# Transposes of the first norm moved, a zero fill shared with ScalarE, fillers taken out of attention 0

## The chip, the cores and the metric

The kernel runs on the eight cores of one Trainium2 chip. Each core takes one batch element and runs the whole network on it; the cores exchange nothing. The metric is the device time in microseconds of the slowest core. A core has five engines that work from queues of their own and wait for one another by semaphores: TensorE (PE in the rows, with its weight loads as PEld), VectorE (DVE), ScalarE (ACT), GpSimd (POOL) and SyncE (SP), which only starts transfers. The kernel's fillers are matmuls on a tile of zeros whose results nobody reads.

## The reference

Two transformer layers on x of shape (8, 256, 256). A modulation of the conditioning gives each layer six vectors, two shifts, two scales and two gates:

```
mod = (silu(c) @ wmod).reshape(8, 6, 1, -1)
sa, ca, ga, sb, cb, gb = mod
h = layernorm(x) * (1 + ca) + sa
x = x + ga * attention_0(h)      # 16 heads of 16, rope on half of each head
h = layernorm(x) * (1 + cb) + sb
x = x + gb * experts(h)          # 16 experts, the best 6 of each token
# layer 1, in the same form:
#   x = x + ga * attention_1(h)  # 16 heads, differential, causal, group norm
#   x = x + gb * ffn(h)          # gate, up and down, inner size 1024
```

A gate has its size raised to at least 0.25. Inputs and output are float32. In the experts and the feed-forward a float32 operand is split into a rounded part (hi) and the rest (lo).

## The kernel before, in words

There is no scheduler: each engine's program is written out by hand in the order in which it runs, and every dependence is a wait for a count of a semaphore. So an instruction that waits holds up all that stand behind it on its engine.

One core's work, in the order of time: load x, the conditioning and the modulation's columns; first norm; QKV of attention 0; attention 0; norm; router and experts (22 tiles of 128 rows); norm; attention 1; norm; feed-forward (8 tiles).

**The start.** SyncE starts the loads in this order: the conditioning, the columns of wmod for the shift (mo0a.columns_in), those for the scale (scale_in), then the QKV weights. ScalarE starts the load of x and of the constants, computes Silu of the conditioning (line 1671), loads the table for Ln and Exp (line 1672), and takes part in the norm: Ln and Exp of the variance give rstd (lines 254 and 257). VectorE clears c.warm (line 1773), sets c.eps, clears the two halves of k_pad that no key is written to (line 1777), and then runs the norm: statistics (236), moments (240), and x normalised, called xn (245). TensorE runs 14 fillers on c.warm, then the modulation: modulation_tensor (line 153) with j in 0, 1 gives the two columns of the shift, and with j in 2, 3 those of the scale; each column is two matmuls, and each matmul of float32 is two passes, so that a half of the modulation shows as x8. norm_tensor (265) transposes xn, four transposes. VectorE copies the columns out as shift and scale (lines 163 and 164, which wait for both halves), and h = xn * scale + shift is made in two halves, one on ScalarE (272) and one on VectorE (279). Both wait for scale, shift and the transposes:

```
def norm_scalar(a, c, s):
    a.wait_ge(s.mo.sems.mod_ready, 2 * (s.i + 1))
    a.wait_ge(s.sems.turned, s.i + 1)
```

Then TensorE projects QKV (308) from h.

**Attention 0.** For each of 16 heads TensorE makes scores by rows (549, for the maxima) and by keys (583), ScalarE the exponentials (670), and in groups of four heads TensorE weighs the values (595). For each group VectorE copies the sums out (707), ScalarE takes Ln and Exp(-1) of them (674 and 679), VectorE scales the output (714), and TensorE projects it (608) with weights that GpSimd has multiplied by the gate (495). The group's projections add up in two PSUM banks; the last one, project(GROUPS - 1), releases the residual add on VectorE (474), first half first. keep_clock (line 107) is the function that issues fillers.

The tile k_pad is read first by the rows of attention 0, ahead of which TensorE waits for pads_set.

Of the kernel before, what the change touches and what calls it, by code (L numbers as in the profile page):

```python
# [21 lines left out]
F32 = mybir.dt.float32  # L22
# [8 lines left out]
P = 128  # L31
T, D = 256, 256
BT = T // P
KD = D // P
# [69 lines left out]
def keep_clock(pe, c, bank, count):  # L104

    for _ in range(count):
        pe.matmul(c.ps[:, bank, :], c.warm[:, 0:P], c.warm[:, :], start=True, stop=True)  # L107
# [141 lines left out]
def norm_scalar_rstd(a, c, s):  # L249

    sems, i = s.sems, s.i
    for t in range(BT):
        a.wait_ge(sems.moments_done, BT * i + t + 1)
        a.activation(c.log_var[:, t:t + 1], c.moments[:, t, 1:2], ACT.Ln, bias=c.eps[:, 0:1]).then_inc(sems.logged, 1)
    for t in range(BT):
        a.wait_ge(sems.logged, BT * i + t + 1)
        a.activation(c.rstd[:, t:t + 1], c.log_var[:, t:t + 1], ACT.Exp, scale=-0.5).then_inc(sems.rstd_done, 1)
# [261 lines left out]
def key0_bank(h):  # L519
    return 1 - h % 2 if h < LATE0 else (4, 5, 0, 1)[(h - LATE0) % 4]  # L520
# [20 lines left out]
def attention0_tensor(pe, c, q, o, mo, next_mo):  # L541
    ps = c.ps

    def rows(h):


        wait_from_one(pe, o.max_done, h - 2)
        for qt in range(BT):
            mm = pe.matmul(ps[:, row0_bank(h), qt * T:(qt + 1) * T], c.q_rows[:, h // 2, qt * P:(qt + 1) * P],  # L549
                           c.k_pad[h % 2][:, h // 2, :], start=(qt == 0), stop=(qt == BT - 1), skip_group_check=True)  # L550
        mm.then_inc(o.scores_done, 1)

    def turn_maxima(g):

        pe.wait_ge(o.max_done, PER_GROUP * (g + 1))

        wait_from_one(pe, o.max_placed, 2 * g)
        for qt in range(BT):
            mm = pe.transpose(ps[0:HEADS, 6, qt * P:(qt + 1) * P], c.maxima[g][:, qt, :], c.ident)
        for qt in range(BT if g in SHARED else 0):  # L560
            mm = pe.matmul(ps[64:64 + HEADS, 6, qt * P:(qt + 1) * P], c.maxima[g][:, qt, :], c.ident,
                           start=(qt == 0), stop=(qt == BT - 1), skip_group_check=True)
        mm.then_inc(o.max_turned, 1)

    def keys(h):

        if h % PER_GROUP == 0:
            pe.wait_ge(o.max_placed, 2 * (h // PER_GROUP + 1))

        if h < LATE0:  # L570
            wait_from_one(pe, o.exp_done, h - 1)
            if h == 0:

                pe.wait_ge(o.max_done, 6)
            if h == 1:

                pe.wait_ge(next_mo.sems.mod_ready, 2 * (next_mo.i + 1))
        elif h < LATE0 + 2:
            pe.wait_ge(o.max_done, HEADS)
        else:  # L580
            pe.wait_ge(o.exp_done, h - 3)
        for kt in range(BT):
            mm = pe.matmul(ps[:, key0_bank(h), kt * T:(kt + 1) * T], c.k_pad[h % 2][:, h // 2, kt * P:(kt + 1) * P],  # L583
                           c.q_rows[:, h // 2, :], start=(kt == 0), stop=(kt == BT - 1), skip_group_check=True)
        mm.then_inc(o.keyed_done, 1)

    def values(g, tiles=range(BT)):

        pe.wait_ge(o.exp_done, PER_GROUP * (g + 1))

        wait_from_one(pe, o.scaled, g - 1)
        for kt in tiles:
            for j in range(PER_GROUP):
                h = PER_GROUP * g + j
                mm = pe.matmul(ps[VT * j:VT * (j + 1), 2 + g % 2, 0:T], q.v[:, kt, h, :],  # L595
                               c.probs[:, h % 8, kt * T:(kt + 1) * T], start=(kt == 0), stop=(kt == BT - 1),
                               skip_group_check=True)
        if BT - 1 in tiles:
            mm.then_inc(o.o_done, 1)

    def project(g):
        pe.wait_ge(o.scaled, g + 1)
        pe.wait_ge(o.wo_gated, g + 1)
        if g == 0:

            pe.wait_ge(o.max_placed, 2 * GROUPS)
        for t in range(BT):
            mm = pe.matmul(ps[:, y0_bank(t), 0:D], c.o[:, g, t * P:(t + 1) * P], c.wo[:, g, :],  # L608
                           start=(g == 0), stop=(g == GROUPS - 1), skip_group_check=True)
            if g == GROUPS - 1:  # L610
                mm.then_inc(o.y_done, 1)

    wait_rows(pe, q, 4)

    pe.wait_ge(q.v_copied, BT)
    for h in range(ROWS_AHEAD0):
        rows(h)
        if h < 2:
            qkv_tensor_turn(pe, c, q, 6 + h, 7 + h)
        elif h < 2 + 2 * KD:  # L620
            modulation_tensor(pe, c, next_mo, h - 2, h - 1)
        else:
            keep_clock(pe, c, 7, 1)
        if h == PER_GROUP:

            wait_rows(pe, q, len(q.plan))
            turn_maxima(0)
    for h in range(HEADS):
        if h < LATE0:
            keys(h)  # L630
        if h in TURN_AT:
            turn_maxima(1 + TURN_AT.index(h))
        if h == LATE0 - 1:
            keys(h + 1)
        if LATE0 <= h + 1 and h + 2 < HEADS:
            keys(h + 2)
        if h + ROWS_AHEAD0 < HEADS:
            rows(h + ROWS_AHEAD0)
        if h in VALUES_AT:
            g, kt = divmod(VALUES_AT.index(h), BT)  # L640
            values(g, (kt,))
        if h in (2, 3):
            gate_tensor(pe, c, mo, h - 2, h - 1)
        if h == PROJECT_AT:
            project(0)

            pe.wait_ge(o.exp_done, HEADS - 3)
    keep_clock(pe, c, key0_bank(HEADS - 4), 3)
    values(GROUPS - 1)
    for g in range(1, GROUPS - 1):  # L650
        project(g)
    keep_clock(pe, c, key0_bank(HEADS - 4), 2)
    project(GROUPS - 1)


# [805 lines left out]
def program(nc, args):  # L1461
    with ExitStack() as stack:
# [160 lines left out]
        @block.tensor  # L1623
        def _(pe):
            pe.wait_ge(warm_set, 1)
            keep_clock(pe, c, 7, 14)
            pe.wait_ge(cond_silu_done, 1)
            modulation_tensor(pe, c, mo0a, 0, KD)
            keep_clock(pe, c, 7, 2)
            modulation_tensor(pe, c, mo0a, KD, 2 * KD)  # L1630
            pe.wait_ge(consts_in, 16)
            norm_tensor(pe, c, norm0a)
            keep_clock(pe, c, 7, 2)
            qkv_tensor_project(pe, c, q0)
            qkv_tensor_turn(pe, c, q0, 0, 6)
            pe.wait_ge(pads_set, 2)
            pe.wait_ge(fills, FILLS)
            attention0_tensor(pe, c, q0, o0, mo0a, mo0b)

            keep_clock(pe, c, 2, 4)  # L1640
            pe.wait_ge(o0.x_added, BT)
            gate_tensor(pe, c, mo0b)
            norm_tensor(pe, c, norm0b)
            keep_clock(pe, c, 2, 4)
            router_tensor(pe, c, r, norm0b)
            pe.wait_ge(c.which_done, 1)
            mlp_tensor(pe, c, moe, lambda: router_tensor_turn(pe, c, r))

            keep_clock(pe, c, 2, 1)
            gate_tensor(pe, c, mo1a)  # L1650
            modulation_tensor(pe, c, mo1a)
            keep_clock(pe, c, 2, 2)
            norm_tensor(pe, c, norm1a)
            keep_clock(pe, c, 2, 4)
            qkv_tensor_project(pe, c, q1)
            qkv_tensor_turn(pe, c, q1, 0, len(q1.plan))
            pe.wait_ge(bf_done, 2)
            attention1_tensor(pe, c, q1, o1, mo1b)

            keep_clock(pe, c, 2, 4)  # L1660
            norm_tensor(pe, c, norm1b)
            gate_tensor(pe, c, mo1b)
            keep_clock(pe, c, 2, 2)
            mlp_tensor(pe, c, ffn, None)

        @block.scalar
        def _(a):
            a.dma_start(c.x[:], args.x).then_inc(x_in, 16)
            a.dma_start(c.consts[:, 0:C_FIRST], args.consts[:, 0:C_FIRST]).then_inc(consts_in, 16)
            a.wait_ge(cond_in, 16)  # L1670
            a.activation(flat(c.cond_silu), flat(c.cond), ACT.Silu).then_inc(cond_silu_done, 1)
            a.preload_act_table_set("natural_log_exp_and_others")
            a.wait_ge(eps_set, 1)
            norm_scalar_rstd(a, c, norm0a)
            norm_scalar(a, c, norm0a)
            for t in range(BT):
                qkv_scalar_plain(a, c, q0, t)
# [94 lines left out]
        def _(v):  # L1772
            v.memset(c.warm[:], 0.0).then_inc(warm_set, 1)  # L1773
            v.memset(c.eps[:], EPS).then_inc(eps_set, 1)
            for half in range(2):
                other = slice(64 * (1 - half), 64 * (1 - half) + 64)
                v.memset(c.k_pad[half][other, :, :].bitcast(F32), 0.0).then_inc(pads_set, 1)
            norm_vector(v, c, norm0a, lambda t: v.wait_ge(x_in, 16))
            modulation_vector(v, c, mo0a)
            norm_vector_h(v, c, norm0a)  # L1780
# [154 lines left out]
```

## Time and profile before

| what | value |
|---|---|
| time, three runs | 191.03 us median (190.74 to 191.07) |
| time of the profiled execution | 191.0 us |
| its span, first to last instruction of the slowest core (core 3) | 188.9 us |
| spans of cores 0 to 7 | 188.6, 187.9, 188.0, 188.9, 188.6, 187.7, 188.8, 187.8 us |
| TensorE busy | 174.3 us, 92% of the span |
| VectorE, ScalarE, GpSimd busy | 64%, 56%, 49% |
| the chain that ended last, by engine | TensorE 71%, VectorE 9%, ScalarE 7%, DMA 5%, issue 4% |

A busy share says little here, since the stages have different limits; a change at one place is read from the chain of waits and the timeline of that place. The profile is one execution. The time is that of the slowest core, and in this kernel the cores share no work, so each core's timeline is a case of its own: they run the same instructions on transfers that land at different times. A transfer that lands late on one core moves all that follows there.

### The profile page before, as it was taken

To read this page: it belongs to the slowest core of one execution; us is meant where nothing else is said; L and a number is where in the kernel's file an instruction comes from. 1 tells how busy PE (TensorE), PEld (TensorE's weight loads), DVE (VectorE), ACT (ScalarE), POOL (GpSimd) and SP (SyncE) were. 2 spreads that over 40 slices of the span, in tenths; PEclk is the share of its full clock that TensorE was granted. 3 is DMA by queue.
4 is the path that set the end of the run, shared out by engine and by line. 5 is a ranking of instruction groups with operands and counts; after the bars stand their busy time and mean duration, and the time that the engine had idled before them with its cause. 6 is when DMAs were issued, how large, how long until landed. Compare 5 with 4: busy or idle time off the path is not lost.

```text
span 188.9 us, 3917 instructions; the slowest of 8 cores (187.7 to 188.9 us)
## 1 busy us (share of the span) xinstructions
PE 174.3 (92%) x1386; PEld 138.3 (73%) x1386; DVE 120.7 (64%) x308; ACT 106.3 (56%) x232; POOL 93.5 (49%) x97
## 2 busy tenths in 40 slices
PE   7798999899799999999999997798999888999992
PEld 2355896456499999999998786565665555789982
DVE  5528896743767666555555899798664566655543
ACT  4327968692358666666666318915666873254340
POOL 8821992079408888888884045492366740000000
PEclk9999999999999999999999999999999999999999
DMA  4799642002502699889998000000000000000001
GB/s 112 206 304 309 208 142 71 3 2 83 149 18 68 156 253 257 249 234 265 266 272 251 25 0 0 3 2 2 1 5 1 4 2 0 3 0 0 3 0 56
DMA packets 9458, 18.82 MB, mean 100 GB/s; under 512 B 1440, under 2 KB 4288, under 8 KB 9440
## 3 DMA queue, kind: packets, MB, share of 16 engines
q1 hardware_dynamic: 9152, 18.24, 34.3%
q10 hardware_dynamic: 288, 0.34, 0.5%
q8 instruction: 11, 0.18, 0.4%
q14 instruction: 7, 0.06, 0.1%
HBM read 18.28 MB, written 0.26 MB: 98 GB/s over the span
## 4 chain that ended last, share of the span: by engine, by line
PE 71%; DVE 9%; ACT 7%; DMA 5%; issue 4%; SPq 1%; POOL 1%; DVEq 0%; ACTq 0%; POOLq 0%
PE ps L827 21%; PE ps L868 10%; PE ps L1178 5%; DMA wmod<-in_wmod 4%; PE ps L107 3%; PE ps L153 3%; PE ps L595 2%; PE ps L1167 2%; PE ps L308 2%; PE ps L583 2%; PE ps L549 2%; PE ps L608 2%; PE ps L1128 2%; PE ps L1211 2%; PE ps L434 2%
## 5 line engine op out<-in xcount | busy, mean ns | idle before, releaser
L767 POOL TENSOR_TENSOR w_lo<-w_raw,w_hi 128x768 fp32r<-128x768 f32 x30 | 55.3, 1849 | 25.6 <-ACT w_hi L759 17.3
L827 PE MATMUL ps<-q_rows,w_hi 128*128 128x256 f32 x240 | 44.5, 284 | 0.0
L827 PEld LDWEIGHTS ps<-q_rows,w_hi 128*128 128x128 f32 x240 | 37.4, 192 | 0.4 <-issue 0.4
L827 PE MATMUL ps<-q_rows,w_lo 128*128 128x256 f32 x120 | 33.7, 283 | 0.0
L868 PE MATMUL ps<-w_hi,q_rows 128*128 128x256 f32 x120 | 26.2, 285 | 0.5 <-DVE q_rows L912 0.5
L759 ACT ACTIVATE w_hi<-w_raw 128x768 fp32r<-128x768 f32 x24 | 20.0, 844 | 9.3 <-PE ps L868 9.3
L827 PEld LDWEIGHTS ps<-q_rows,w_lo 128*128 128x128 f32 x120 | 23.0, 192 | 0.0
L868 PEld LDWEIGHTS ps<-w_hi,q_rows 128*128 128x128 f32 x120 | 20.7, 191 | 0.9 <-DVE q_rows L912 0.9
L904 DVE TENSOR_TENSOR ps<-probs,ps 128x256 f32<-128x256 f32 x22 | 9.4, 429 | 17.9 <-PE ps L857 17.8
L107 PE MATMUL ps<-warm 128*128 128x512 bf16 x58 | 18.6, 420 | 1.3 <-DVE warm L1773 1.3
L1438 POOL TENSOR_SCALAR_AFFINE_SELECT probs<-probs 128x256 f32<-128x256 f32 (+1 forms) x24 | 11.7, 490 | 13.5 <-ACT probs L1281 13.4
L880 ACT ACTIVATE probs<-ps 128x256 f32<-128x256 f32 x30 | 11.5, 384 | 11.7 <-PE ps L827 11.7
L899 DVE TENSOR_TENSOR probs<-probs,ps 128x256 f32<-128x256 f32 x30 | 12.6, 420 | 7.9 <-ACT probs L880 6.3
L1281 ACT ACTIVATE probs<-ps 128x512 f32<-128x512 f32 x24 | 13.7, 584 | 6.1 <-PE ps L1167 5.4
L868 PE MATMUL ps<-w_lo,q_rows 128*128 128x256 f32 x60 | 17.0, 283 | 0.0
L700 DVE TENSOR_REDUCE maxima<-ps 128x2 f32<-128x512 f32 x16 | 10.5, 689 | 2.3 <-PE ps L549 2.2
L1333 DVE TENSOR_REDUCE unit_maxima<-ps 128x2 f32<-128x512 f32 x16 | 10.4, 685 | 2.0 <-PE ps L1130 1.6
L868 PEld LDWEIGHTS ps<-w_lo,q_rows 128*128 128x128 f32 x60 | 11.5, 192 | 0.0
L308 PE MATMUL ps<-w_attn,h 128*128 128x256 f32 (+2 forms) x48 | 10.9, 383 | 0.3 <-ACT h L272 0.3
L670 ACT ACTIVATE probs<-ps 128x512 f32<-128x512 f32 x16 | 9.0, 593 | 3.3 <-PE ps L583 3.2
L107 PEld LDWEIGHTS ps<-warm 128*128 128x128 bf16 x58 | 6.1, 109 | 6.1 <-issue 2.5
L308 PEld LDWEIGHTS ps<-w_attn,h 128*128 128x128 f32 x48 | 7.9, 190 | 3.6 <-issue 1.9
(179 smaller groups left out, 353.1 us busy)
## 6 DMA issues: line engine op xcount, KB each, us to landing
w_raw<-in_w_tiles SPq DMA_DIRECT2D x30, 384.0 KB, 5.0
wmod<-in_wmod SPq DMA_DIRECT2D x8, 256.0 KB, 5.7
w_attn<-in_w_attn SPq DMA_DIRECT2D x4, 320.0 KB, 6.0
w_attn<-in_w_attn SPq DMA_DIRECT2D x2, 512.0 KB, 10.1
wmod<-in_wmod SPq DMA_DIRECT2D x1, 1024.0 KB, 11.0
x_tokens<-in_x ACTq DMA_DIRECT2D x1, 256.0 KB, 3.4
w_attn<-in_w_attn SPq DMA_DIRECT2D x1, 256.0 KB, 8.4
q_rows<-max_rows SPq DMA_DIRECT2D x16, 2.0 KB
```

What stands on the lines that cost most here:

```text
L107: pe.matmul(c.ps[:, bank, :], c.warm[:, 0:P], c.warm[:, :], start=True, stop=True)
L308: mm = pe.matmul(c.ps[:, bank, at:at + hi - lo], c.h[:, k, t * P:(t + 1) * P], c.w_qkv[:, k, lo:hi], start=(k == 0), stop=(k == KD - 1))
L700: v.tensor_reduce(c.maxima[h // PER_GROUP][:, :, h:h + 1], ps[:, row0_bank(h), :].rearrange("p (q k) -> p q k", q=BT), AX.X, ALU.max).then ...
L759: eng.activation(w.hi[t % W_SLOTS][:], w.raw[:, t % RAW_SLOTS, :], ACT.Copy).then_inc(w.hi_done, 1)
L767: g.tensor_tensor(w.lo[t % W_SLOTS][:], w.raw[:, t % RAW_SLOTS, :], w.hi[t % W_SLOTS][:].bitcast(F32), ALU.subtract)\
L827: mm = pe.matmul(c.ps[:, up_bank(n), part * T:(part + 1) * T], a[:, at:at + P], b[:, k, :], start=(first and e == 0), stop=(last and e == ...
L868: mm = pe.matmul(c.ps[:, y_bank(t), 0:D], a[:, n % 2, t * P:(t + 1) * P], b[:, 2 * KD * P:], start=(n == m.first and e == 0), stop=(n == m ...
L880: a.activation(c.silu[:, n % 2, :], c.ps[:, up_bank(n), 0:T], ACT.Silu).then_inc(m.sems.silu_done, 1)
L899: v.tensor_tensor(c.act[:, n % 2, :], c.silu[:, n % 2, :], c.ps[:, up_bank(n), T:2 * T], ALU.mult)\
L1281: a.activation(c.probs[:, m % PROB_SLOTS, :], ps[:, key_bank(m), :], ACT.Exp, scale=SCALE).then_inc(o.exp_done, 1)
L1333: v.tensor_reduce(o.maxima[p][:, 1, i:4:2], by_half(bank), AX.X, ALU.max).then_inc(o.max_done, 1)
L1438: g_.affine_select(out=at, in_=at, compare_op=ALU.is_ge, fill=0.0, base=0, pattern=[[0, count], [1, P]], channel_multiplier=-1).then_inc(o ...
```

## The change

Three edits, and one that follows from the second.

On TensorE the four transposes of the first norm, with the wait for the constants, move from behind the scale half of the modulation to a place ahead of it and of the two fillers before it. Two fillers still stand before the scale half, and two before the QKV projection.

The zero fill of k_pad is shared: VectorE keeps one of its two memsets, and ScalarE clears the other half in four pieces of 64x512, copies from c.warm. The first stands ahead of Silu, the other three between rstd and h. TensorE's wait for pads_set asks for five pieces in place of two.

At the end of attention 0, three fillers with a wait for the 13th exponential, and two fillers ahead of the last projection, are gone.

```diff
@@ attention0_tensor
         if h == PROJECT_AT:
             project(0)
-
-            pe.wait_ge(o.exp_done, HEADS - 3)
-    keep_clock(pe, c, key0_bank(HEADS - 4), 3)
     values(GROUPS - 1)
     for g in range(1, GROUPS - 1):
         project(g)
-    keep_clock(pe, c, key0_bank(HEADS - 4), 2)
     project(GROUPS - 1)
@@ block.tensor
             modulation_tensor(pe, c, mo0a, 0, KD)
-            keep_clock(pe, c, 7, 2)
-            modulation_tensor(pe, c, mo0a, KD, 2 * KD)
             pe.wait_ge(consts_in, 16)
             norm_tensor(pe, c, norm0a)
             keep_clock(pe, c, 7, 2)
+            modulation_tensor(pe, c, mo0a, KD, 2 * KD)
+            keep_clock(pe, c, 7, 2)
             qkv_tensor_project(pe, c, q0)
             qkv_tensor_turn(pe, c, q0, 0, 6)
-            pe.wait_ge(pads_set, 2)
+            pe.wait_ge(pads_set, 5)
@@ block.scalar
             a.dma_start(c.consts[:, 0:C_FIRST], args.consts[:, 0:C_FIRST]).then_inc(consts_in, 16)
+
+            def clear_pad(piece):
+                a.activation(c.k_pad[1][0:64, 2 * piece:2 * piece + 2, :], c.warm[0:64, :].rearrange("p (j n) -> p j n", j=2),
+                             ACT.Copy).then_inc(pads_set, 1)
+
+            a.wait_ge(warm_set, 1)
+            clear_pad(0)
             a.wait_ge(cond_in, 16)
             a.activation(flat(c.cond_silu), flat(c.cond), ACT.Silu).then_inc(cond_silu_done, 1)
             a.preload_act_table_set("natural_log_exp_and_others")
             a.wait_ge(eps_set, 1)
             norm_scalar_rstd(a, c, norm0a)
+            for piece in range(1, 4):
+                clear_pad(piece)
             norm_scalar(a, c, norm0a)
@@ block.vector
-            for half in range(2):
-                other = slice(64 * (1 - half), 64 * (1 - half) + 64)
-                v.memset(c.k_pad[half][other, :, :].bitcast(F32), 0.0).then_inc(pads_set, 1)
+            v.memset(c.k_pad[0][64:P, :, :].bitcast(F32), 0.0).then_inc(pads_set, 1)
```

How the instructions stand on TensorE at the start, before and then in the changed kernel (L153 is the modulation, L265 the transposes of xn, L107 the fillers, L308 the QKV projection):

```order
L107 MATMUL ps<-warm 128x512 x14
L153 MATMUL ps<-cond_silu,wmod 128x64 x4
L107 MATMUL ps<-warm 128x512 x2
L153 MATMUL ps<-cond_silu,wmod 128x64 x4
L265 MATMUL ps<-consts_t,ln_xn 128x128 x4
L107 MATMUL ps<-warm 128x512 x2
L308 MATMUL ps<-w_attn,h 128x512 x4
```

```order
L107 MATMUL ps<-warm 128x512 x14
L153 MATMUL ps<-cond_silu,wmod 128x64 x4
L265 MATMUL ps<-consts_t,ln_xn 128x128 x4
L107 MATMUL ps<-warm 128x512 x2
L153 MATMUL ps<-cond_silu,wmod 128x64 x4
L107 MATMUL ps<-warm 128x512 x2
L308 MATMUL ps<-w_attn,h 128x512 x4
```

The transposes stand ahead of the scale half (the second L153) and of the two fillers before it.

On ScalarE at the start, before and then in the changed kernel (a table load stands ahead of the first function of a set; L1668 of the changed kernel is clear_pad):

```order
L1671 ACT_TABLE_LOAD
L1671 ACTIVATE cond_silu<-cond 128x4
L1672 ACT_TABLE_LOAD
L254 ACTIVATE ln_log_var<-ln_moments,eps 128x1 x2
L257 ACTIVATE ln_rstd<-ln_log_var 128x1 x2
L272 ACTIVATE h<-ps,shift0a,scale0a 128x256
```

```order
L1668 ACT_TABLE_LOAD
L1668 ACTIVATE k_pad<-warm 64x512
L1674 ACT_TABLE_LOAD
L1674 ACTIVATE cond_silu<-cond 128x4
L1675 ACT_TABLE_LOAD
L254 ACTIVATE ln_log_var<-ln_moments,eps 128x1 x2
L257 ACTIVATE ln_rstd<-ln_log_var 128x1 x2
L1668 ACTIVATE k_pad<-warm 64x512 x3
L272 ACTIVATE h<-ps,shift0a,scale0a 128x256
```

There are three table loads ahead of Ln in place of two, one copy ahead of Silu and three between rstd and h.

On TensorE at the end of attention 0, the difference (L595 values, L608 projections, L107 fillers, L173 the gate of the next part):

```order
 L608 MATMUL ps<-w_attn,o 128x256 x2
-L107 MATMUL ps<-warm 128x512 x3
 L595 MATMUL ps<-probs,values 32x256 x8
-L608 MATMUL ps<-w_attn,o 128x256 x4
-L107 MATMUL ps<-warm 128x512 x2
-L608 MATMUL ps<-w_attn,o 128x256 x2
+L608 MATMUL ps<-w_attn,o 128x256 x6
 L107 MATMUL ps<-warm 128x512 x4
 L173 MATMUL ps<-wmod,cond_wide 128x256 x2
```

The last group's values follow projection 0 directly, and the three projections after them stand in one row.

## Rows read from the trace of the kernel before

**Rows 1.** Cores of the profiled execution: span, mean granted clock

```profile
core 3: 188.9 us, clock 1.000
...
core 5: 187.7 us, clock 0.997
core 6: 188.8 us, clock 1.000
```

**Rows 2.** Timeline of core 3, 0 to 12 us: start, us, engine, line, operation [idle, releaser]

```profile
1.73 1.28 ACT L1671 ACT_TABLE_LOAD   x1 [1.73 <-PEq L1871]
...
4.27 1.28 ACT L1672 ACT_TABLE_LOAD   x1
...
6.50 0.48 ACT L254 ACTIVATE ln_log_var<-ln_moments,eps 128x1 f32<-128x1 f32 x2 [0.95 <-DVE ln_moments L240]
...
7.11 0.73 DVE L245 TENSOR_SCALAR ln_xn<-x_tokens,ln_moments,ln_rstd 128x256 f32<-128x256 f32 x2 [0.46 <-ACT ln_rstd L257]
...
7.17 1.08 PE L153 MATMUL ps<-cond_silu,wmod 128*128 128x64 f32 x8 [0.78 <-DMA wmod<-in_wmod]
...
8.08 0.59 PE L107 MATMUL ps<-warm 128*128 128x512 bf16 x2
...
9.29 1.08 PE L153 MATMUL ps<-cond_silu,wmod 128*128 128x64 f32 x8 [0.61 <-DMA wmod<-in_wmod]
...
10.48 0.15 DVE L164 TENSOR_SCALAR scale0a<-ps 128x2 f32<-128x2 f32 x1
```

**Rows 3.** Chain of waits of core 3, 10 to 12 us: start, us, what

```profile
10.37 0.46 PE ps L265 x4
...
10.91 0.57 ACT h L272
```

**Rows 4.** The timeline of core 6, 7 to 11 us

```profile
7.96 1.08 PE L153 MATMUL ps<-cond_silu,wmod 128*128 128x64 f32 x8 [1.35 <-DMA wmod<-in_wmod]
...
9.30 1.00 PE L153 MATMUL ps<-cond_silu,wmod 128*128 128x64 f32 x8
...
10.42 0.15 DVE L164 TENSOR_SCALAR scale0a<-ps 128x2 f32<-128x2 f32 x1
...
10.84 0.56 ACT L272 ACTIVATE h<-ps,shift0a,scale0a 128x256 f32<-128x256 f32 x1 [3.62 <-PE ps L265]
```

**Rows 5.** The timeline of core 5, 9 to 12.5 us

```profile
9.79 0.56 ACT L272 ACTIVATE h<-ps,shift0a,scale0a 128x256 f32<-128x256 f32 x1 [2.58 <-PE ps L265]
...
10.46 2.38 PE L308 MATMUL ps<-w_attn,h 128*128 128x512 f32 x5 [0.33 <-DVE h L279]
```

**Rows 6.** Chain of waits of core 3, end of attention 0

```profile
42.14 0.65 PE ps L107 x3
42.79 1.00 PE ps L595 x16
43.79 1.93 PE ps L608 x8
45.71 0.43 PE ps L107 x2
46.14 0.45 PE ps L608 x2
```

**Rows 7.** Timeline of core 3, end of attention 0

```profile
38.76 2.81 POOL L495 TENSOR_TENSOR w_attn<-w_attn,gate0a 128x256 f32<-128x256 f32 x4 [9.32 <-DVE gate0a L206]
...
40.86 1.08 ACT L670 ACTIVATE probs<-ps 128x512 f32<-128x512 f32 x2
...
42.73 0.42 DVE L714 TENSOR_TENSOR o<-ps,roped 128x256 f32<-128x256 f32 x1 [0.93 <-ACT roped L679]
...
43.86 0.44 DVE L707 STREAM_SHUFFLE roped<-ps 128x256 f32<-128x256 f32 x1
...
45.23 0.42 DVE L714 TENSOR_TENSOR o<-ps,roped 128x256 f32<-128x256 f32 x1 [0.93 <-ACT roped L679]
```

**Rows 8.** Instructions on the tile k_pad, 0 to 30 us: ns min/median/max

```profile
L445 ACT ACTIVATE k_pad<-ps x6: 591/592/594, 19.0 to 23.3; 64x512 fp32r<-64x512 f32 x6
```

## The prediction

> **What bounds the kernel now.** I read the view of the cores first: the granted clock is 0.997 to 1.000 of full speed, and the spans lie 1.2 us apart, core 3 ending last at 188.9, core 6 at 188.8, core 5 first at 187.7 [rows 1]. Then the timeline of the start, core by core, since that is where the cores part. On core 3 TensorE waits for two DMAs of modulation columns: the shift half (line 153) starts at 7.17, two fillers follow at 8.08, and the scale half can only start at 9.29, when its columns have landed. The transposes of the normalised x come after that [rows 2]; they end at 10.37 + 0.46 = 10.83 and release the two halves of h, at 10.91 on ScalarE [rows 3]. VectorE had the scale ready at 10.48 + 0.15 = 10.63 [rows 2]. So on core 3 the last thing h waits for is the transposes.
>
> Core 6 is another case: its shift columns come late, the shift half starts at 7.96, and the scale half at 9.30 follows straight behind work without a wait; h starts at 10.84 [rows 4]. Core 5 has h at 9.79, 1.12 before core 3 [rows 5], and ends 1.2 before it [rows 1]. What is won or lost ahead of h reaches the end nearly one for one.
>
> At the end of attention 0 the chain of waits of core 3 runs on TensorE alone: three fillers 0.65, the last group's values 1.00, the projections of groups 1 and 2 1.93, two fillers 0.43, half of the last projection 0.45, done at 46.59 [rows 6]. All five fillers stand on the path.
>
> **The change, part by part.** The sum is made against the profiled execution: 191.0 us, of which 188.9 is the span of its slowest core and 2.1 lies around it; the median of the runs is 191.03, so what is taken off the one is taken off the other.
>
> *Transposes ahead of the scale half.* On TensorE the order becomes shift half, four transposes, two fillers, scale half, two fillers. The shift half streams for 8.08 - 7.17 = 0.91 [rows 2], the transposes for 0.46 [rows 3], two fillers for 0.43 [rows 6]. On core 3 the normalised x is ready at 7.11 + 0.73 = 7.84, ahead of 8.08, so the transposes run 8.08 to 8.54 and the fillers to 8.97, and the scale half still starts at 9.29 with its data; the moved work has 0.32 of cover. The scale is then ready at 10.63 as before [rows 2], and h starts between that and 0.08 later (the step from transposes to h took 0.08): 0.20 to 0.28 earlier. I take 0.24. On core 6 nothing is waited for between the halves, so the moved transposes push the scale half: 7.96 + 0.91 + 0.46 + 0.43 = 9.76 in place of 9.30. The scale was ready at 10.57 and is so at 11.03, and h starts at 11.03 to 11.11 against 10.84: 0.19 to 0.27 later [rows 4]. I take 0.23. The next thing h leads to, the QKV projection, has its weights early enough: on core 5 it ran at 10.46 [rows 5]. It is the last wait only on a core whose weights land after h; no row says when they land on core 3, and a late landing would cost there no more than the 0.24 that is won.
>
> *Zero fill on ScalarE.* VectorE loses a memset ahead of the norm's statistics; ScalarE gets four copies of 64x512. The nearest row is its copy into the same tile, 0.592 [rows 8]. The order view shows that the first copy stands ahead of Silu and brings a third table load. A load takes 1.28, the first from 1.73 to 3.01, the second from 4.27; and Ln, at 6.50, stood idle for 0.95 until VectorE's moments came [rows 2]. So Silu had ended at 4.27, and its input was there. The new chain: load to 3.01, copy to 3.60, load to 4.88, Silu (I give it half of the Ln pair's 0.48) to 5.12, load to 6.40. Ln can start at 6.40 against 6.50: the added 1.87 fits into the idle time with 0.10 left, and VectorE's shorter queue can bring no more than that 0.10, because ScalarE takes its place as the bound of the norm. Without that cover each 0.1 us of ScalarE would delay the transposes by 0.1, of which core 3 can bear 9.29 - 0.46 - 0.43 - 7.84 = 0.56. Silu itself comes 0.85 later, 2 us ahead of the shift half. The other three copies, 1.78 in all, stand between rstd and h on ScalarE: from about 7.1 to 8.9, where it was idle until 10.91. TensorE's wait for five pads in place of two lies behind the QKV projection, so after 11, and costs nothing. I book nothing, between -0.10 and 0.
>
> Here a rule of the Trainium skill speaks against the change. "ScalarE: Activation LUTs", section "What ACT_TABLE_LOAD costs", puts a switch at some 1.28 us for the load and some 1.38 more for a drain. By it the sum would lose 4.1 us of ScalarE time on three loads, h on core 3 would come at about 14.1, and the kernel would take some 193.2. The trace agrees on the 1.28 but not on the rest: Ln ran 0.95 after its load had ended [rows 2].
>
> *Fillers at the end of attention 0.* Five go, 0.65 + 0.43 = 1.08 of the chain, and a wait for the 13th exponential, which the values' own wait for all 16 covers. Each wait behind them must be in time. The exponentials end at 40.86 + 1.08 = 41.94 [rows 7], ahead of 42.14, where the fillers began [rows 6]; so the values end at 43.14. VectorE reads them 0.07 later, at 43.21 in place of 43.86; it is free from 42.73 + 0.42 = 43.15, cushion 0.06. That chain (copy, two steps of ScalarE, scaling) is moved by 0.65 as a whole, and its last scaling ends at 45.65 - 0.65 = 45.00 [rows 7]. TensorE ends projections 1 and 2 at 45.71 - 0.65 = 45.06, so the last one has a cushion of 0.06 too, and its first half ends at 45.51. GpSimd's gated weights, 38.76 + 2.81 = 41.57 [rows 7], are in time. The gain is 1.08 where both cushions hold, and some 0.1 less where the last projection starts from a wait: 0.98 to 1.08, and I take 1.04. The fillers' cover was TensorE's clock; the matmuls on both sides close up, so no idle time longer than today's appears. At the start core 6 stood idle for 1.35 and its eight passes took 1.08, as on core 3 after 0.61 [rows 2, 4].
>
> Sum: core 3 188.9 - 0.24 - 1.04 = 187.62; core 6 188.8 + 0.23 - 1.04 = 187.99. The slowest is now core 6, the span falls by 0.91, and 191.0 becomes **190.1**.
>
> **The rivals.**
> *No core has late shift columns.* Where the slowest core is one that waits for its scale columns, the start wins its 0.24 in the time too: 191.0 - 1.28 = 189.7. For it: which core's columns come late is a matter of the DMAs of one execution. Against: core 6 was only 0.1 behind the slowest, and of eight cores one is easily late.
> *TensorE stands idle where the fillers stood.* The cushions are 0.06, and the exponentials leave 0.2. If they go by the 0.65 of the first three, 0.43 - 0.23 = 0.20 is left: 190.8. Against: the fed chain moves as a whole [rows 7].
> *A later wait swallows it.* If the experts' weights or a DMA later sets the time: 191.0. Against: core 5, which keeps its 1.1 us to the end [rows 1, 5].
> *ScalarE's chain becomes the bound (slower).* Its place is the three loads ahead of Ln. Rows leave room for up to 0.95 of hidden cost behind a load [rows 2]. With all of it, Ln comes 2.85 later, at 9.25, x is normalised 1.34 on, at 10.59, the scale half starts at 11.48 and h at 12.86: 1.95 later, less 1.04, so 191.9. It turns slower from 0.65 per load. Against: the load ahead of Ln was no longer than the others, and nothing in the row asks for a hidden cost. The Trainium skill's "ScalarE: Activation LUTs", as above, would bring this case, at some 193.2.
>
> **How the numbers follow.** Forecast 0.62, no late core 0.27, idle TensorE 0.05, swallowed 0.03, ScalarE 0.03. A difference under 0.2%, about 0.4 us, cannot be told from none: faster 0.89, same 0.08, slower 0.03. The forecast's own range is 189.9 to 190.4; with the second case and its like spread below, 189.5 to 190.5 holds eight in ten.
>
> **What would show it.** In the changed profile: a third table load ahead of Silu and Ln near 6.4; transposes right behind the shift half on every core; on a core that waits for scale columns h 1.34 to 1.42 after the scale half starts, where it was 1.62; on a core with late shift columns no wait between the halves. At the end of attention 0 the last scaling and the end of projection 2 within 0.1 us of each other, and the residual add 1.0 to 1.1 earlier against the start of h. It would be wrong if Ln comes after 7, if TensorE shows idle time ahead of the last group's values, or if its passes there take twice their time.

## The result and the profile after

The changed kernel takes 192.74 us in the median of four runs (192.46 to 193.25); the kernel before, on the same chip, took 191.05. The ratio is 1.0093, with a 95% interval of 1.0068 to 1.0118: slower by about 1.7 us, where 190.1 was predicted. Medians below are of all executions; the ratios leave out the slow ones, and the counts of late cores those near 207 us, in which a whole die shows a lower clock. The profiled execution took 193.25 us. Its cores, span and mean granted clock, answer to [rows 1]:

```profile
core 0: 187.7 us, clock 0.998
core 1: 188.7 us, clock 1.000
core 2: 190.4 us, clock 0.979
core 3: 191.0 us, clock 0.981
core 4: 191.3 us, clock 0.979
core 5: 187.8 us, clock 1.000
```

Before, no clock was under 0.996 and no core over 188.9. Now three cores of eight are at 0.98, and these three end last; in the other three timed executions it was one or two cores. Cores 1 and 4 are a pair to compare: h starts on them at 10.77 and 10.81, but they end 2.6 us apart.

Core 4, the slowest. Its granted clock by stretch (start:end, length, busy time of TensorE, its weight loads, VectorE, ScalarE and GpSimd with counts, then PEclk, DMA share, GB/s), from the view of windows:

```profile
48.00:50.00 2.00, 0.37 (x3) 0.25 (x3) 1.90 (x2) 0.10 (x1) 1.43 (x1) 1.00 0.47 172
50.00:50.50 0.50, 0.50 (x4) 0.36 (x4) 0.00 (x0) 0.00 (x0) 0.00 (x0) 0.69 0.17 49
50.50:52.00 1.50, 1.50 (x5) 0.66 (x4) 1.35 (x4) 0.98 (x2) 0.00 (x0) 0.50 0.75 244
...
56.00:57.00 1.00, 1.00 (x7) 1.00 (x6) 0.78 (x5) 0.38 (x1) 0.00 (x0) 0.50 0.00 0
57.00:58.00 1.00, 1.00 (x10) 1.00 (x9) 0.31 (x1) 0.00 (x0) 0.00 (x0) 0.99 0.00 0
```

From about 50.2 to 57.0 us the clock stands at half, the 1.2 GHz level, with TensorE busy throughout. On core 1 it stays at 1.00 there. The distance between the two cores is there by then: the same block of the experts' matmuls (L823 x18) starts at 59.36 on core 4 and at 56.61 on core 1. What TensorE did before it fell, in core 4's timeline:

```profile
45.92 1.03 PE L107 MATMUL ps<-warm 128*128 128x512 bf16 x4
46.78 1.03 PE L173 MATMUL ps<-wmod,cond_wide 128*128 128x256 f32 x4
47.62 1.80 POOL L763 TENSOR_TENSOR w_lo<-w_raw,w_hi 128x768 fp32r<-128x768 f32 x1
47.99 1.91 DVE L245 TENSOR_SCALAR ln_xn<-x_tokens,ln_moments,ln_rstd 128x256 f32<-128x256 f32 x2 [0.46 <-ACT ln_rstd L257]
49.63 0.84 PE L265 MATMUL ps<-consts_t,ln_xn 128*128 128x128 f32 x4 [1.82 <-DVE ln_xn L245]
50.26 1.91 PE L107 MATMUL ps<-warm 128*128 128x512 bf16 x4
```

This is the second norm, directly behind attention 0. TensorE stands idle for 1.82 us, waiting for the normalised x (L245). Those two VectorE instructions take 1.91, and the four fillers behind the transposes take 1.91 in place of 1.03. The same place in the kernel before, timeline of core 3:

```profile
47.74 1.80 POOL L767 TENSOR_TENSOR w_lo<-w_raw,w_hi 128x768 fp32r<-128x768 f32 x1
...
48.91 1.10 DVE L245 TENSOR_SCALAR ln_xn<-x_tokens,ln_moments,ln_rstd 128x256 f32<-128x256 f32 x2 [0.46 <-ACT ln_rstd L257]
...
49.75 0.76 PE L265 MATMUL ps<-consts_t,ln_xn 128*128 128x128 f32 x4 [1.01 <-DVE ln_xn L245]
```

The wait was 1.01 us, the pair of xn took 1.10 (its first instruction 0.78), and the clock stayed at 1.00. Of line 245 the view of one line gives, before and then after (duration ns min/median/max):

```profile
L245 DVE TENSOR_SCALAR ln_xn<-x_tokens,ln_moments,ln_rstd x8: 401/412/779, 7.1 to 165.2; 128x256 f32<-128x256 f32 x8
```

```profile
L245 DVE TENSOR_SCALAR ln_xn<-x_tokens,ln_moments,ln_rstd x8: 402/411/1581, 7.1 to 167.7; 128x256 f32<-128x256 f32 x8
```

One of eight, the first of the second norm, is long in both kernels, and twice as long now. What runs beside it is GpSimd's sixth weight split (L763 after, L767 before). It stands from 47.62 to 49.42 on core 4, that is 36.81 after h; before, on core 3, it stood from 47.74 to 49.54, 36.83 after its h. So the split kept its place, and everything else came closer. The chain of waits of core 4 shows how far:

```profile
42.02 1.00 PE ps L595 x16
43.02 1.92 PE ps L608 x8
...
44.95 0.71 PE ps L608 x2
...
45.69 0.42 DVE x_tokens L474
...
47.99 1.59 DVE ln_xn L245
```

Measured from the start of h, the residual add (L474) comes 34.88 us later; before, it came at 46.61, 35.70 after h. So 0.82 us was won at the end of attention 0. The transposes of the second norm come 38.82 after h, and before 38.84 (49.75 - 10.91). Of the 0.82 nothing is left there.

The start, on the same core: ScalarE's timeline to h, and TensorE's scale half, which answer to [rows 2, 3].

```profile
1.72 1.28 ACT L1668 ACT_TABLE_LOAD   x1 [1.72 <-PEq L1874]
3.02 0.63 ACT L1668 ACTIVATE k_pad<-warm 64x512 fp32r<-64x512 bf16 x1
3.67 1.28 ACT L1674 ACT_TABLE_LOAD   x1
4.96 0.20 ACT L1674 ACTIVATE cond_silu<-cond 128x4 f32<-128x4 f32 x1
5.18 1.28 ACT L1675 ACT_TABLE_LOAD   x1
6.48 0.48 ACT L254 ACTIVATE ln_log_var<-ln_moments,eps 128x1 f32<-128x1 f32 x2
...
10.81 0.56 ACT L272 ACTIVATE h<-ps,shift0a,scale0a 128x256 f32<-128x256 f32 x1 [2.06 <-DVE scale0a L164]
```

```profile
9.43 1.08 PE L153 MATMUL ps<-cond_silu,wmod 128*128 128x64 f32 x8 [0.69 <-DMA wmod<-in_wmod]
```

Three loads, each followed by its function 0.02 later, Ln at 6.48, and h 1.38 behind the start of the scale half. That is as predicted.

The sum, core 4 after against core 3 before: h 0.10 earlier, the transposes of the second norm 0.02 earlier against h, and 2.6 for the fallen clock: 188.9 - 0.12 + 2.6 = 191.4, found 191.3.

### The profile page after: what moved, and what is told of

It reads as the page before. It is cut to its first block, busy times and chain, and to the rows that moved or that the text cites. A ratio compares the mean times of both kernels' runs of the same rounds, so it can differ in the third digit from the quotient of the medians.

```text
span 191.3 us, 3911 instructions; the slowest of 8 cores (187.7 to 191.3 us)
## 1 busy us (share of the span) xinstructions
PE 176.6 (92%) x1381; PEld 140.6 (73%) x1381; DVE 120.2 (63%) x307; ACT 109.8 (57%) x237; POOL 93.5 (49%) x97
## 4 chain that ended last, share of the span: by engine, by line
PE 72%; DVE 9%; ACT 7%; DMA 5%; issue 4%; SPq 1%; POOL 1%; DVEq 0%; ACTq 0%; POOLq 0%
PE ps L823 24%; PE ps L864 10%; PE ps L1174 5%; DMA wmod<-in_wmod 4%; PE ps L107 3%; PE ps L153 3%; PE ps L595 2%; PE ps L1163 2%; PE ps L608 2%; PE ps L308 2%; PE ps L583 2%; PE ps L549 2%; PE ps L1124 2%; PE ps L1207 2%; PE ps L434 2%
## 5 line engine op out<-in xcount | busy, mean ns | idle before, releaser
L763 POOL TENSOR_TENSOR w_lo<-w_raw,w_hi 128x768 fp32r<-128x768 f32 x30 | 55.3, 1850 | 28.2 <-ACT w_hi L755 20.0
L823 PE MATMUL ps<-q_rows,w_hi 128*128 128x256 f32 x240 | 46.0, 290 | 0.0
L823 PEld LDWEIGHTS ps<-q_rows,w_hi 128*128 128x128 f32 x240 | 38.7, 198 | 0.4 <-issue 0.4
L823 PE MATMUL ps<-q_rows,w_lo 128*128 128x256 f32 x120 | 34.5, 288 | 0.0
L823 PEld LDWEIGHTS ps<-q_rows,w_lo 128*128 128x128 f32 x120 | 23.7, 197 | 0.0
L107 PE MATMUL ps<-warm 128*128 128x512 bf16 x53 | 18.4, 450 | 1.3 <-DVE warm L1778 1.3
L876 ACT ACTIVATE probs<-ps 128x256 f32<-128x256 f32 x30 | 11.5, 384 | 12.5 <-PE ps L823 12.4
L308 PE MATMUL ps<-w_attn,h 128*128 128x256 f32 (+2 forms) x48 | 10.9, 383 | 0.5 <-ACT h L272 0.5
L308 PEld LDWEIGHTS ps<-w_attn,h 128*128 128x128 f32 x48 | 7.9, 190 | 3.8 <-issue 1.9
L107 PEld LDWEIGHTS ps<-warm 128*128 128x128 bf16 x53 | 5.8, 114 | 6.3 <-issue 3.5
```

Source lines behind the costliest of these rows:

```text
L308: mm = pe.matmul(c.ps[:, bank, at:at + hi - lo], c.h[:, k, t * P:(t + 1) * P], c.w_qkv[:, k, lo:hi], start=(k == 0), stop=(k == KD - 1))
L763: g.tensor_tensor(w.lo[t % W_SLOTS][:], w.raw[:, t % RAW_SLOTS, :], w.hi[t % W_SLOTS][:].bitcast(F32), ALU.subtract)\
L823: mm = pe.matmul(c.ps[:, up_bank(n), part * T:(part + 1) * T], a[:, at:at + P], b[:, k, :], start=(first and e == 0), stop=(last and e == ...
L876: a.activation(c.silu[:, n % 2, :], c.ps[:, up_bank(n), 0:T], ACT.Silu).then_inc(m.sems.silu_done, 1)
```

## The experiments

Three theories stood after this reading. A: the split holds up xn, so that what attention 0 gives back turns into idle time of TensorE, and the clock falls behind that. B: the clock falls because the fillers are missing, wherever the idle time is. C: the new start drops the clock. In all runs below the time of before is that on the same chip, 190.89 to 191.04 in the median.

**The five fillers back (start alone changed).** The changed kernel, with the five fillers and their wait put back as in the kernel before:

```diff
             project(0)
+            pe.wait_ge(o.exp_done, HEADS - 3)
+    keep_clock(pe, c, key0_bank(HEADS - 4), 3)
...
+    keep_clock(pe, c, key0_bank(HEADS - 4), 2)
     project(GROUPS - 1)
```

> The changed kernel with the five fillers and their wait put back, so that only the edits at the start are left. Theory A (GpSimd's sixth split holds up the second norm's normalisation until it ends; with the fillers gone VectorE reaches it 1 us earlier, waits it out, TensorE's idle stretch ahead of the transposes grows from 1.0 to 1.8 us, and its clock falls on some cores): normalisation 0.78 + 0.40 and idle 1.0 as in the kernel before, granted clock 1.00 between 48 and 58 us on all cores, 190.7 to 191.2. Theory B (the fillers as such held the clock, whatever the gap): the same here, no fall. Theory C (the start edits make the clock fall): the fall stays, 192.5 or more.

Measured: 191.07 us, ratio 1.002 (0.9981 to 1.0060). The xn pair is back at 1.10, TensorE's wait at 1.01 to 1.03, and no core's clock falls between 46 and 58 us. So the loss belongs to the missing fillers, and the new start by itself gains nothing that can be measured, with an interval that would still hold a gain of 0.19%. Three of its ten executions were near 193: in each, one single core ended about 2.7 us behind the others. I come back to these.

**The fillers removed, nothing else.** The kernel before without the five fillers.

> The kernel before with the five fillers and their wait taken out, nothing else. Theories A and B: the fall of the clock on one to three cores of eight, 192.3 to 193.3, normalisation of the second norm 1.5 to 1.6 for its first half. Theory C: no fall, about 190.0.

Measured: 193.53 us, ratio 1.0105 (1.0055 to 1.0154). C falls: the old start has the same loss. It is a little larger than A and B allowed (192.3 to 193.3, one to three cores). Spans and clocks of two of its cores, and these cores' waits for xn:

```profile
core 0: 191.1 us, clock 0.979
...
core 2: 188.2 us, clock 1.000
```

```profile
49.39 0.91 PE L265 MATMUL ps<-consts_t,ln_xn 128*128 128x128 f32 x4 [1.82 <-DVE ln_xn L245]
```

```profile
48.88 0.76 PE L265 MATMUL ps<-consts_t,ln_xn 128*128 128x128 f32 x4 [1.84 <-DVE ln_xn L245]
```

The first of the two rows is core 0's, the second core 2's. The wait is the same, and four of eight cores (0, 1, 4, 7) then run at 0.50 and four at 1.00. So the wait makes the fall possible and not certain; what else decides is left open.

**The casts of two weight tiles on ScalarE.** The changed kernel; GpSimd no longer casts tiles 4 and 5 ahead of their splits, ScalarE does, in gaps of attention 0. No filler comes back; GpSimd has 1.7 us less to do and reaches the sixth split earlier.

```diff
-def attention0_scalar(a, c, o, next_mo):
+def attention0_scalar(a, c, o, next_mo, w):
...
+    a.wait_ge(w.hi_done, EARLY_SPLITS - 2)
+    weights_hi(a, w, EARLY_SPLITS - 2, True)
...
+    weights_hi(a, w, EARLY_SPLITS - 1, True)
...
-                weights_hi(g, w, t, False)
+                if t < EARLY_SPLITS - 2:
+                    weights_hi(g, w, t, False)
```

> The changed kernel with the rounding (hi part) of weight tiles 4 and 5 moved from GpSimd to ScalarE, where ScalarE waits at the end of attention 0; GpSimd's last split ahead of the experts then ends some 1.7 us earlier, before the second norm's normalisation. Theory A: both halves of the normalisation take 0.40 to 0.42, TensorE's idle stretch ahead of the transposes is 0.6 to 0.8 us, no fall of the clock, 189.4 to 190.1. Theory B: the normalisation is as short, but the clock still falls on some cores, 191 or more. Theory C: the same as B.

Measured: 189.74 us, ratio 0.9943 (0.9910 to 0.9976), faster than both kernels. The timeline of its core 5:

```profile
42.28 5.37 POOL L766 TENSOR_TENSOR w_lo<-w_raw,w_hi 128x768 fp32r<-128x768 f32 x3
...
47.98 0.74 DVE L245 TENSOR_SCALAR ln_xn<-x_tokens,ln_moments,ln_rstd 128x256 f32<-128x256 f32 x2 [0.46 <-ACT ln_rstd L257]
...
48.45 0.76 PE L265 MATMUL ps<-consts_t,ln_xn 128*128 128x128 f32 x4 [0.65 <-DVE ln_xn L245]
```

The splits end at 47.65, 0.33 ahead of xn; the pair takes 0.74, TensorE waits 0.65, and no clock falls there on any core. B falls: the fillers are still missing.

**Fillers in the gap.** The changed kernel with six fillers between the second gate's matmuls and the second norm's transposes (`keep_clock(pe, c, 2, 6)` ahead of `norm_tensor(pe, c, norm0b)`), so that the split still holds xn up but TensorE is not idle.

> The changed kernel with six fillers between the second gate's product and the transposes of the second norm, 1.28 us of work in the idle stretch. Theory A: the normalisation's first half stays at 1.5 to 1.6, the idle stretch shrinks to some 0.4, no fall, and with the gain at the end of attention 0 still lost to GpSimd's split 190.5 to 190.9. Theory B: the clock falls still on some cores, 192 or more, as the fillers missing at the end of attention 0 are not put back. Theory C: as B.

Measured: 191.37 us, ratio 1.0015 (0.9983 to 1.0047). Core 4:

```profile
46.97 1.46 PE L107 MATMUL ps<-warm 128*128 128x512 bf16 x6
48.95 0.76 PE L265 MATMUL ps<-consts_t,ln_xn 128*128 128x128 f32 x4 [0.52 <-DVE ln_xn L245]
```

The xn pair stays at 1.87 to 1.91, TensorE's wait is about 0.5, and no clock falls between 46 and 58 us. The time is above the 190.5 to 190.9 that A gave; three of the ten executions have a single late core, and the median of the other seven is 191.01. So the two halves of A are separate: the hold-up takes the gain away, and the idle time behind it takes the clock. With the first alone the change would be worth nothing.

**Only one wait more.** The changed kernel; GpSimd's sixth split starts when both xn instructions are done. No cast is moved.

```diff
                 weights_hi(g, w, t, False)
+                if t == EARLY_SPLITS - 1:
+                    g.wait_ge(norm0b.sems.xn_done, 2 * BT)
                 weights_lo(g, w, t)
```

> The changed kernel with one wait more: GpSimd's sixth split starts only when both xn instructions of the second norm are done. No cast moves, no filler comes back. Theory A (the overlap with the split is what lengthens xn): the xn pair is 0.74 us at 48.0, TensorE idle ahead of the transposes is 0.65 instead of 1.82, and the granted clock stays at 1.00 from 46 to 58 us on every core. The split then runs from 48.8 to 50.6 and holds one of VectorE's casts of h behind 49.9 instead, for 0.6 us at most, so 189.8 to 190.4. Theory B (the clock falls because fillers are missing, or xn is long for another reason): 192.7, as the changed kernel.

Measured: 189.85 us, ratio 0.9960 (0.9926 to 0.9995). Core 4:

```profile
47.05 0.73 DVE L245 TENSOR_SCALAR ln_xn<-x_tokens,ln_moments,ln_rstd 128x256 f32<-128x256 f32 x2 [0.46 <-ACT ln_rstd L257]
47.52 0.76 PE L265 MATMUL ps<-consts_t,ln_xn 128*128 128x128 f32 x4 [0.65 <-DVE ln_xn L245]
47.87 1.81 POOL L763 TENSOR_TENSOR w_lo<-w_raw,w_hi 128x768 fp32r<-128x768 f32 x1 [1.28 <-DVE ln_xn L245]
48.98 0.85 DVE L796 CAST q_rows<-h 128x256 fp32r<-128x256 f32 x1
```

This is the cleanest of the tests: the work is that of the changed kernel, only the order of two instructions on different engines differs, and 2.9 us go. The hold-up moved as expected: the cast of h (L796), 0.29 without a split beside it, takes 0.85.

**The casts alone, fillers kept.** The kernel before, with the two casts on ScalarE and nothing else, to price the hold-up that it had already.

> The kernel before, with its fillers and its old start, but the casts of weight tiles 4 and 5 on ScalarE instead of GpSimd, so that GpSimd's sixth split ends near 47.7 us instead of 49.5, ahead of the second norm's xn at 48.9. Theory A (the split holds the first xn instruction, which costs the kernel before 0.37 us already): the xn pair falls from 1.10 to 0.74, the transposes start at 49.4 instead of 49.75, and the time is 190.6 (0.4 below the kernel before). Rival (the gain of the casts in the earlier run came from somewhere else on GpSimd or ScalarE, not from xn): 189.9 or less, with the pair still 0.74. Rival (a hold-up hidden in the kernel before): 191.0.

Measured: 190.51 us, ratio 0.9979 (0.9944 to 1.0015). The pair falls to 0.73 and 0.74 on every core, and the transposes of the second norm come 38.51 after h on core 6 (48.79 - 10.28) in place of 38.84: 0.33 earlier, close to the 0.36 by which the pair is shorter. The time fits, though its interval alone would not show it.

**The old start with the two good parts.** The run of the casts on ScalarE, with the start of the kernel before. The next three kernels all have the fillers of attention 0 removed and the casts on ScalarE.

> The five fillers removed and the two casts on ScalarE, with the start of the kernel before (scale half ahead of the transposes, both zero fills on VectorE). Theory S (the new order at the start makes the single cores that end 2 us late, by a longer stretch without matmuls ahead of the scale half): median 189.8 to 190.0, since the new start is worth 0.1 on the slowest core, and none of ten times over 190.8. Rival N (late columns make them in any order): median the same, two or three of ten times near 191.5, as with the new start.

Measured: 189.56 us, ratio 0.9927 (0.9896 to 0.9958), one of seven executions at 193.61. The median is under the expected 189.8: the new start is worth nothing on the slowest core, or a little less.

**Four more fillers in the new start.** Between the first norm's transposes and the scale half, `keep_clock(pe, c, 7, 6)` in place of 2.

> The changed kernel with the two casts on ScalarE and four more fillers (0.86 us) between the first norm's transposes and the scale half, so that TensorE is busy to 9.6 us instead of 8.7. Theory S: the times near 191.5 go away (none of ten over 190.8), and the median is 189.7 to 190.0, since the slowest core's columns come only at 9.1 to 9.5 and hide most of the four. Rival N: two or three of ten stay near 191.5. If the start's fillers were on the path of the slowest core in full: 190.6.

Measured: 190.14 us, ratio 0.9956 (0.9939 to 0.9973), times from 189.93 to 190.32. Every execution with one late core is gone, and 0.4 us is paid for it: the fillers push the scale half to 9.45 or later on all cores. That late cores are gone is what theory S said, though eleven executions are few; its time had 190.0 as the upper end, 0.14 short.

**The new start in its two halves.** First the order of TensorE alone, with the zero fills on VectorE; then the zero fill on ScalarE alone, with the old order.

> The fillers removed and the two casts on ScalarE as in the run with the old start, and of the new start only the order: the first norm's transposes ahead of the scale half, with both zero fills on VectorE. The earlier result (old start 189.56, new start 189.74) says that the new start as a whole gains nothing on the slowest core. If the order is what costs (theory S, single cores late by 2 us more often than with the old start): median 189.7, two or three of ten times over 190.8. If late columns come by chance in any order (rival N): median 189.5 to 189.7, none or one of ten over 190.8. By the prediction's own step, 1.38 us from the scale half to h instead of 1.62 on the core with the latest columns: 189.3.

> The other half of the new start: the zero fill of the second k_pad half on ScalarE with its third table load, and the old order of shift half, scale half, transposes. Only VectorE's and ScalarE's work ahead of xn changes, and the path runs through the columns and the scale half, so 189.5 to 189.6, as the run with the old start. If the third table load or the Silu that it pushes to 4.96 us were behind the late columns: 189.7 and two or three of ten over 190.8, with the latest column of the profile at 9.4 or later.

Measured: order only 189.87 us, ratio 0.9934 (0.9916 to 0.9952), one of six at 194.57; fill only 189.61 us, ratio 0.9926 (0.9911 to 0.9941), none of six late. One late execution of six decides nothing between S and N, and 189.87 is above what either gave. The 189.3 of the prediction's step is not there; in the profile no core waits for its scale columns, so the step that saves time isn't in play in that execution. With the fill alone, xn and the shift half come early on some cores (h at 9.30 on core 5, the earliest seen), but the core with the latest columns has h at 10.79 as ever.

**The single late cores.** These are another matter than the main loss, which they leave untouched; they blur the price of the start. Counted as executions in which the last core stands over 1.5 us behind the median core: with the new order 11 of 46 (fillers back, casts on ScalarE, fillers in the gap, one wait more, order only), with the old order 5 of 85 (before, casts alone, old start, fill only), and with four more fillers in the new order none of 11. Two are in profiles. In the run with fillers in the gap, core 1 (span 191.3) has its scale columns at 10.43:

```profile
10.43 1.08 PE L153 MATMUL ps<-cond_silu,wmod 128*128 128x64 f32 x8 [1.70 <-DMA wmod<-in_wmod]
...
12.46 4.86 PE L308 MATMUL ps<-w_attn,h 128*128 128x512 f32 x7 [0.52 <-ACT h L272]
```

```profile
12.00:14.00 2.00, 1.54 (x2) 0.84 (x3) 0.76 (x3) 0.37 (x1) 0.00 (x0) 0.58 0.98 296
14.00:16.00 2.00, 2.00 (x4) 0.80 (x3) 0.00 (x0) 0.00 (x0) 0.00 (x0) 0.57 1.02 323
```

The second fence is its windows from 12 to 16 us. Idle for 1.70, the scale half and two fillers, idle for 0.52, and the QKV projection starts at half clock (0.57 is the mean of a stretch that ends at about 15.7 us). Core 5 of the run with one wait more shows the same, with 1.52 and 0.30 idle. In the run with the fill alone, in the old order, core 1 waits even longer, and its clock holds (timeline, then the window from 12 to 14 us):

```profile
9.17 1.08 PE L153 MATMUL ps<-cond_silu,wmod 128*128 128x64 f32 x8 [1.92 <-DMA wmod<-in_wmod]
10.09 0.61 PE L265 MATMUL ps<-consts_t,ln_xn 128*128 128x128 f32 x4
```

```profile
12.00:14.00 2.00, 2.00 (x6) 0.91 (x5) 0.08 (x1) 0.38 (x1) 0.00 (x0) 1.00 0.94 310
```

There the transposes still stand between the scale half and h, and the wait behind them is 0.33. The counts and these rows agree with a clock that falls more easily in the new order, but the columns of the fallen cores also came a microsecond later (10.43 and 10.27 against 9.17). Whether the order brings the fall, or late columns do that came by chance, is not settled; that a late column and a fallen clock stand together in both profiles is shown.

## Why the prediction was wrong

**The step that failed** is the last one on attention 0: "the matmuls on both sides close up, so no idle time longer than today's appears". On both sides of the fillers they did close up, as told. But the time won was followed only to the residual add. Between it and the next matmul that needs it lies the second norm, and there GpSimd's split had a fixed place. The wait ahead of the transposes went from 1.01 to 1.82, and behind it three cores lost 2.6 us of clock.

**The rival that came half true was given 0.03.** "A later wait swallows it" says where the gain went, though not the loss; it was set aside because core 5 kept its 1.1 us to the end. That evidence was of another kind: a core whose h comes early has all of its engines early, GpSimd's split with them. A change in the middle of attention 0 moves TensorE against GpSimd, and cores that start at different times say nothing on that. The fact that would have told was in the trace of before: the xn pair of the second norm takes 1.10, where the first norm's takes 0.73 [rows 2], and its first instruction ends 0.15 behind the split. Taken as a wait for the split, the step gives: xn cannot end its first instruction before 49.54 + 0.15 = 49.69, so attention 0 gives nothing, and the prediction's own start terms are all that is left: core 6 at 188.8 + 0.23, 191.1 us, no faster than before. The run with fillers in the gap, which has this and no fall there, took 191.37.

The Trainium skill has the mechanism, on "SBUF — State Buffer", section "Who interferes with whom": VectorE shares one pair of SBUF ports with GpSimd, an operation such as tensor_scalar or cast in a two-port mode and a GpSimd operation shut each other out for a whole instruction, and the one that comes second stands still until the first is through. The traces agree at three places, where a lengthened VectorE instruction ends 0.15 us behind the split: the xn of before (49.69 against 49.54), that of after (49.57 against 49.42), and the cast of h in the run with one wait more (49.83 against 49.68).

**The loss of clock was in no rival.** The prediction weighed idle time of TensorE by the 1.35 that core 6 had at the start without harm, and looked for it only among the matmuls beside the fillers. None of its signs of being wrong came: Ln is at 6.48, the last group's values follow without a wait and take 1.00. The sign that failed is the residual add, 0.82 earlier where 1.0 to 1.1 was forecast. That 192.74 lies between the 191.9 and 193.2 of the rival of ScalarE's loads is chance, as that rival needed Ln at 9.25 or later. The size of the loss is in the pair of cores 1 and 4: 2.6 us for some 7 us at half clock.

**A term that was mis-sized.** The five fillers were booked at 1.04; the add came 0.82 earlier. The three ahead of the values gave their 0.65 in full: the values start 31.21 after h, where the three fillers started 31.23 after it [rows 6]. The two ahead of the last projection gave 0.17 of 0.43. They had covered that projection's weight load on TensorE, which loads the scaled output o. The cushion held: the scaling is done at 44.47 + 0.42 = 44.89, projections 1 and 2 at 44.94. But the load can start only behind the scaling, at 44.95 in PEld's row, and with nothing left to run beside it the first half takes 0.71, load included, where it took 0.45. The prediction allowed 0.1 for a start from a wait, not 0.26.

**The start.** Nearly all of its steps held. Three table loads, Ln at 6.48 (predicted 6.40), ScalarE in VectorE's place as the bound of the norm (VectorE's moments end at 5.35), and on cores 1, 3 and 4, which wait for scale columns, h 1.37 to 1.38 behind the start of the scale half, where it was 1.62. The transposes come right behind the shift half on five cores; on cores 1, 2 and 5 the shift columns land so early that TensorE waits 0.43 to 0.66 for xn first. The step on core 6 had no case here, since no shift half starts later than 7.12; core 3 of the run with the order only is one, where the halves start at 7.51 and 9.30 without a wait and h at 10.60, 3.09 behind the first, in place of 2.88 on core 6 before: 0.21 later, where 0.23 was booked. The drain that would have made the loads longer is not there: each function starts 0.02 behind its load. What failed is the step from h to the time. A gain of 0.24 on a core with late columns is lost again when the latest columns differ from one execution to the next by more: they came at 8.90 to 9.52 in five profiles with the old order, and at 9.37 to 10.43 in the five with the new one in which a core waited for them and no fillers were added. Whether this difference is chance is open; the runs with and without the new start show no gain.

**What the kernel is worth without the collision.** The run with the casts on ScalarE and the old start, 189.56, and that with the fill alone, 189.61, are the best versions found, both over 0.7% faster than the kernel before. Of the 1.3 to 1.4 us, 0.82 come from the fillers and 0.36 from the hold-up that the kernel before already paid, 1.18 together. On core 0 of the run with the old start the transposes of the second norm come 37.65 after h (48.35 - 10.70) in place of 38.84, which is 1.19 earlier. The rest, 0.2, is within what the runs differ by.

## What to carry to other kernels

A gain on one engine is followed to the next place where another engine's work, which does not move with it, stands in the way; what a core that starts earlier shows is no evidence for that, since all its engines start earlier. In a profile, look for one instruction of a group that takes longer than its sisters, and for what runs beside it: its neighbour is a wait that no view names. And before fillers are taken out, look at the next idle stretch of TensorE behind them, as that is where the time won will turn up if something else holds.

## What the runs showed of the hardware

- A VectorE instruction of 0.41 us took 1.58 beside a GpSimd split of 1.80, and ended 0.15 behind it; the view of waits names VectorE as the cause of TensorE's wait, and GpSimd nowhere.
- Not every VectorE instruction beside a split is held up. The statistics of the second norm (L236) take 0.74 for the pair on core 5 of the run with the casts on ScalarE, wholly beside a split (46.45 to 47.19, the splits end at 47.65); the eight of that core lie between 0.41 and 0.43 each.
- After nearly the same idle stretch of 1.78 to 1.84 us, ahead of the transposes of the second norm, some cores of a kernel fell to half clock and others did not: three of eight in the profile of after, four of eight with the fillers removed alone. At the start, a wait of 1.92 (the fill alone, core 1) passed without a fall; waits of 1.70 (fillers in the gap, core 1) and 1.52 (one wait more, core 5), each with a second one of 0.52 and 0.30 behind it, did not. The length of one idle stretch does not decide by itself.
- Half clock lasted about 7 us behind attention 0 and cost 2.6 us.
